# The first expert layer: up products and Gelu beside a routing search with three candidates a round, down products weighted into the tokens

**Profile.** One profiled execution on the slowest core, in us unless ns is written; L12 is line 12 of the kernel. 1 busy time (PEld: TensorE's weight loads), 2 busy tenths in 40 slices (PEclk: granted clock), 3 DMA queues, 4 the chain that ended last, 5 costly groups with the idle time before them and its releaser, 6 DMA issues. The chain is left out here.

```text
span 3062.3 us, 83109 instructions
## 1 busy us (share of the span) xinstructions
PE 2682.0 (88%) x32710; PEld 1612.8 (53%) x32710; DVE 2023.6 (66%) x6463; ACT 1451.6 (47%) x2240; POOL 1367.4 (45%) x1210
## 2 busy tenths in 40 slices
PE   4679999999962956999999999999999999997498
PEld 3523333333361643666666666666666666665265
DVE  3468888888745346766766676766766667672655
ACT  2347777777700313554544545445455454443222
POOL 2000000000000003887887887878878878786200
PEclk8779999999955976999999999999999999998699
DMA  5521111111000011000000000000000000001000
GB/s 154 151 70 24 26 21 24 26 24 23 13 28 0 1 49 47 7 18 12 7 18 12 7 25 5 20 12 7 16 14 18 12 7 7 7 4 49 0 0 14
DMA packets 109769, 75.21 MB, mean 25 GB/s; under 512 B 43923, under 2 KB 101723, under 8 KB 108896
## 3 DMA queue, kind: packets, MB, share of 16 engines
q1 hardware_dynamic: 109408, 70.16, 8.3%
HBM read 56.70 MB, written 13.43 MB: 23 GB/s over the span
## 5 line engine op out<-in xcount | busy, mean ns | idle before, releaser
L1443 ACT ACTIVATE a_probs<-psS 128x1024 f32<-128x1024 f32 (+1 forms) x448 | 431.3, 963 | 630.5 <-PE psS L1324 626.2
L628 ACT ACTIVATE a_probs<-psS 128x1024 f32<-128x1024 f32 (+2 forms) x512 | 443.3, 866 | 209.2 <-PE psS L569 209.0
L1760 POOL TENSOR_TENSOR a_acc<-a_acc,a_probs 128x512 f32<-128x512 f32 x320 | 407.0, 1272 | 226.1 <-ACT a_probs L1443 222.9
L1766 POOL MEMSET a_shut<- 128x3328 f16 x1 | 2.9, 2871 | 1091.6 <-POOLq L1125 1091.6
L1347 PE MATMUL psX<-a_probs,a_values 128*64 128x256 f32 x3328 | 445.2, 385 | 1.7 <-issue 0.2
L655 DVE CUSTOM_DVE_ANT_0 a_junk<-psT,a_mask 128x384 f16<-128x384 f32 (+1 forms) x683 | 378.1, 573 | 62.0 <-PE psT L545 42.3
L1762 POOL TENSOR_TENSOR a_acc<-a_acc,a_probs 128x512 f32<-128x512 f32 x320 | 406.8, 1271 | 25.1
L1604 DVE CUSTOM_DVE_ANT_0 a_junk<-psT,a_mask 128x400 f16<-128x400 f32 (+1 forms) x514 | 282.4, 572 | 154.0 <-PE psS L1299 87.7
L1604 DVE CUSTOM_DVE_ANT_0 a_junk<-psS,a_mask 128x400 f16<-128x400 f32 (+1 forms) x510 | 280.5, 572 | 151.0 <-PE psT L1299 88.5
L1347 PEld LDWEIGHTS psX<-a_probs,a_values 128*64 128x64 f32 x3328 | 224.4, 137 | 104.7 <-issue 24.6
L1734 POOL TENSOR_TENSOR a_klo<-a_kt,a_khi 128x400 f16<-128x400 f32 (+1 forms) x256 | 242.5, 947 | 21.8 <-ACT a_khi L1495 21.8
(11 more groups left out here) (331 smaller groups left out, 5662.8 us busy)
## 6 DMA issues: line engine op xcount, KB each, us to landing
a_kd<-p_kst SPq DMA_DIRECT2D x24, 416.0 KB, 3.3
a_wq<-in_wq SPq DMA_DIRECT2D x64, 128.0 KB, 2.1
a_keys<-a_kd SPq DMA_DIRECT2D x96, 75.0 KB
p_ctx<-in_ctx SPq DMA_DIRECT2D x8, 768.0 KB
a_ctx<-in_ctx SPq DMA_DIRECT2D x8, 768.0 KB
a_queries<-a_lowest SPq DMA_DIRECT2D x256, 0.5 KB, 2.0
p_mask_raw<-in_mask_t SPq DMA_DIRECT2D x16, 224.0 KB, 4.6
a_queries<-a_qd SPq DMA_DIRECT2D x64, 52.0 KB
```

The lines of the kernel that those rows point to most:

```text
L628: nc.scalar.activation(dst, src, ACT.Exp).then_inc(exp_done, 1)
L1443: nc.scalar.activation(dst, src, ACT.Exp).then_inc(exp_done, 1)
L1760: nc.gpsimd.tensor_tensor(acc, acc, src[:, :, 0, :], ALU.add).then_inc(sum_step, 1)
```

**Timings so far.**

| what | us |
|---|---|
| time, median of 3 runs (lowest to highest) | 3059.16 (3056.86 to 3059.53) |
| span of the profiled execution | 3062.3 |
| PE busy | 2682.0 (88%) |
| DVE busy | 2023.6 (66%) |
| ACT busy | 1451.6 (47%) |
| normalization of the first experts starts | 885.53 |
| first round of the search starts | 909.30 |
| first up product starts | 996.70 |
| last operation on `x` in this layer ends | 1115.55 |

**Reference program.**

```python
def _layernorm(x, axis=-1, eps=1e-05):
    m = jnp.mean(x, axis=axis, keepdims=True)
    v = jnp.var(x, axis=axis, keepdims=True)
    return (x - m) / jnp.sqrt(v + eps)
...
    def _L0_ffn_ref(x, Wg, W1, W2):                 # x (8, 256, 128), Wg (128, 8), W1 (8, 128, 256), W2 (8, 256, 128)
        B, S, D = x.shape
        E = Wg.shape[1]
        T = B * S
        cap = max(1, T // E)                        # 256
        xt = x.reshape(T, D)
        probs = jax.nn.softmax(xt @ Wg, axis=-1)
        pT = probs.T
        _, top_idx = jax.lax.top_k(pT, cap)
        sel = jnp.zeros((E, T), dtype=bool).at[jnp.arange(E)[:, None], top_idx].set(True)
        masked = jnp.where(sel, pT, -jnp.inf)
        assigned = sel.any(axis=0)
        tok2exp = jnp.where(assigned, jnp.argmax(masked, axis=0), jnp.argmax(pT, axis=0))
        weights = jnp.take_along_axis(probs, tok2exp[:, None], axis=1)[:, 0]
        out = jnp.zeros_like(xt)
        for e in range(E):
            gate = jnp.where(tok2exp == e, weights, 0.0)
            h = jax.nn.gelu(xt @ W1[e], approximate=False) @ W2[e]
            out = out + gate[:, None] * h
        return out.reshape(B, S, D)
...
    x = x + jnp.tanh(g_xattn[0]) * _L0_xattn_ref(_layernorm(x), ...)     # cross attention, 1601 keys
    x = x + jnp.tanh(g_ffn[0]) * _L0_ffn_ref(_layernorm(x), L0_ffn_Wg, L0_ffn_W1, L0_ffn_W2)
    x = x + jnp.tanh(g_xattn[1]) * _L1_xattn_ref(_layernorm(x), ...)     # cross attention, 1601 keys
    x = x + jnp.tanh(g_ffn[1]) * _L1_ffn_ref(_layernorm(x), ...)         # 32 experts, 6 of them for each token
    return x
```

**Modification.** The two blocks become one. The normalization reports each quarter of the tokens, so the turning, the copies and the logits go quarter by quarter. Once the logits are issued, TensorE runs all 64 up products (two for each of 32 units), and ScalarE writes all Gelu results to one large tile `hid`. The search goes on beside it on VectorE: 15 rounds of two bits, each comparing three candidates (384 numbers for each partition in place of 128) and counting them in float16; the product that adds the counts is float16 and stands in TensorE's program after every third up product. The counts of earlier equal values come from four wide additions in place of fifteen narrow ones. The gate carries the layer's factor, and after all up products the down products run through a ring of six PSUM banks, each result being weighted and added straight to `m.x`; `acc` is gone. The loops are unrolled. The diff below shows lines that come in and a few that stay; the code that they stand in for is that of the section before.

```diff
-def ln_vector(nc, dve, m, s, src, dst, done_before):
+def ln_vector(nc, dve, m, s, src, dst, done_before, quarter_done=None):
...
+        if quarter_done is not None and k % 4 == 3:
+            ins.then_inc(quarter_done, 1)
+    if quarter_done is not None:
+        dve.wait_ge(quarter_done, NT // 4)
+        dve.sem_inc(s.ln, 2)
+    else:
+        ins.then_inc(s.ln, 2)
...
+UNITS0 = X0 * TOK // BANK
+ROUNDS0 = 15
+FIRST_COUNT, COUNT_EVERY = 3, 3
...
+    count_after = {FIRST_COUNT + COUNT_EVERY * r: r for r in range(ROUNDS0)}
+    GT_AFTER = FIRST_COUNT + COUNT_EVERY * ROUNDS0 + 1
+    RANK_AFTER = GT_AFTER + 3
...
+        down_banks = [m.psT[0][:, :], m.psT[1][:, :]] + [m.psS[:, i * BANK:(i + 1) * BANK] for i in range(4)]
+        RING = len(down_banks)
...
+        def unit(n):
+            return n // (TOK // BANK), n % (TOK // BANK)
...
+                sp.dma_start(wg[:, :], dram["wg"]).then_inc(wg_loaded, 16)
+                sp.dma_start(w1[:, :, :], dram["w1"].rearrange("e d f -> d e f")).then_inc(loaded, 16)
+                sp.dma_start(w2[:, :, :, :], dram["w2"].rearrange("e (h f) d -> f e h d", f=P)).then_inc(loaded, 16)
...
+                def turn(q):
+                    pe.wait_ge(normed, q + 1)
+                    for k in range(4 * q, 4 * q + 4):
+                        ins = nc.tensor.transpose(m.psS[:, k * P:(k + 1) * P], m.xn[:, k, :], m.ident[:, :])
+                    ins.then_inc(turned, 1)
+                def logits(q):
+                    if q < 3:
+                        pe.wait_ge(xt_taken, q + 1)
+                    else:
+                        pe.wait_ge(xt_last, 1)
+                    for k in range(4 * q, 4 * q + 4):
+                        ins = nc.tensor.matmul(lg[:, k, :], m.xT[:, k * P:(k + 1) * P], wg[:, :], start=True, stop=True)
+                    if q == 3:
+                        ins.then_inc(logits_done, 1)
+                def up(n, h):
+                    e, blk = unit(n)
+                    if n >= 2 and h == 0:
+                        pe.wait_ge(gelu_done, n - 1)
+                    o = (2 * (n % 2) + h) * BANK
+                    ins = nc.tensor.matmul(m.psS[:, o:o + BANK], w1[:, e, h * P:(h + 1) * P],
+                                           m.xT[:, blk * BANK:(blk + 1) * BANK], start=True, stop=True)
+                    if h == 1:
+                        ins.then_inc(hidden, 1)
+                def add_counts(r):
+                    pe.wait_ge(counts, r + 1)
+                    nc.tensor.matmul(m.psO[:, 0:3 * X0], ones16[:, :], count16[:, :, :].rearrange("p j e -> p (j e)"),
+                                     start=True, stop=True).then_inc(counted, 1)
+                def find_ranks():
+                    pe.wait_ge(counts, ROUNDS0 + 2)
+                    eq2 = eq[:, PAD:PAD + NT, :].rearrange("p k e -> p (k e)")
+                    nc.tensor.matmul(m.psT[2][:, 0:NT * X0], m.below[:, :], eq2, start=True, stop=False)
+                    nc.tensor.matmul(m.psT[2][:, 0:NT * X0], m.ones[:, :], before[:, :, :].rearrange("p k e -> p (k e)"),
+                                     start=False, stop=True).then_inc(counted, 1)
+                def down(n):
+                    e, blk = unit(n)
+                    if n < RING:
+                        pe.wait_ge(gelu_done, n + 1 if n < 2 else UNITS0)
+                    else:
+                        pe.wait_ge(added, n - RING + 1)
+                    for k in range(KB):
+                        for h in range(2):
+                            o = blk * BANK + k * P
+                            ins = nc.tensor.matmul(down_banks[n % RING][:, k * P:(k + 1) * P], hid[:, e, h, o:o + P],
+                                                   w2[:, e, h, :], start=(h == 0), stop=(h == 1))
+                    ins.then_inc(out_full, 1)
+                turn(0)
+                turn(1)
+                pe.wait_ge(wg_loaded, 16)
+                logits(0)
+                turn(2)
+                logits(1)
+                turn(3)
+                logits(2)
+                logits(3)
+                pe.wait_ge(loaded, 32)
+                for half in range(2 * UNITS0):
+                    up(half // 2, half % 2)
+                    if half + 1 in count_after:
+                        add_counts(count_after[half + 1])
+                    if half + 1 == GT_AFTER:
+                        add_counts(ROUNDS0)
+                    if half + 1 == RANK_AFTER:
+                        find_ranks()
+                for n in range(UNITS0):
+                    down(n)
...
+                for q in range(3):
+                    act.wait_ge(turned, q + 1)
+                    nc.scalar.copy(m.xT[:, q * BANK:(q + 1) * BANK], m.psS[:, q * BANK:(q + 1) * BANK]).then_inc(xt_taken, 1)
                 act.wait_ge(steps, 2)
                 nc.scalar.activation(probs[:, :, :], probs[:, :, :], ACT.Exp).then_inc(exp_done, 1)
+                for n in range(UNITS0):
+                    e, blk = unit(n)
+                    act.wait_ge(hidden, n + 1)
+                    o = 2 * (n % 2) * BANK
+                    nc.scalar.activation(hid[:, e, :, blk * BANK:(blk + 1) * BANK],
+                                         m.psS[:, o:o + 2 * BANK].rearrange("p (h t) -> p h t", h=2),
+                                         ACT.Gelu).then_inc(gelu_done, 1)
...
+                ln_vector(nc, dve, m, s, m.x, m.xn, 1, normed)
+                dve.wait_ge(turned, 4)
+                nc.vector.tensor_copy(m.xT[:, 3 * BANK:4 * BANK], m.psS[:, 3 * BANK:4 * BANK]).then_inc(xt_last, 1)
...
+                for r in range(ROUNDS0):
+                    step(nc.vector.tensor_tensor(cand[:, :, :], cur[:, :].unsqueeze(1).to_broadcast([P, 4, X0]),
+                                                 bits[:, :].unsqueeze(2).to_broadcast([P, 4, X0]), ALU.bitwise_or))
+                    step(nc.vector.tensor_tensor(ge[:, :, :, :], probs[:, :, :].unsqueeze(2).to_broadcast([P, NT, 3, X0]),
+                                                 candf[:, 1:4, :].unsqueeze(1).to_broadcast([P, NT, 3, X0]), ALU.is_ge))
+                    with nc.allow_low_precision(reason="whole numbers up to 16"):
+                        nc.vector.tensor_reduce(count16[:, :, :].rearrange("p j e -> p (j e)"),
+                                                ge[:, :, :, :].rearrange("p k j e -> p (j e) k"), AX.X,
+                                                ALU.add).then_inc(counts, 1)
+                    step(nc.vector.tensor_scalar(bits[:, :], bits[:, :], 2, None, ALU.logical_shift_right))
+                    dve.wait_ge(counted, r + 1)
+                    step(nc.vector.scalar_tensor_tensor(candf[:, 1:4, :], sums, float(CAP), candf[:, 1:4, :],
+                                                        ALU.is_ge, ALU.mult))
+                    step(nc.vector.tensor_reduce(curf, candf.rearrange("p j e -> p e j"), AX.X, ALU.max))
...
+                step(nc.vector.tensor_tensor(pairs2[:, PAD:PAD + NT, :], shifted(eq, 1), shifted(eq, 2), ALU.add))
+                step(nc.vector.tensor_tensor(fours[:, PAD:PAD + NT, :], shifted(pairs2, 0), shifted(pairs2, 2), ALU.add))
+                step(nc.vector.tensor_tensor(pairs2[:, PAD:PAD + NT, :], shifted(fours, 0), shifted(fours, 4), ALU.add))
+                nc.vector.tensor_tensor(before[:, :, :], shifted(pairs2, 0), shifted(pairs2, 8), ALU.add).then_inc(counts, 1)
...
+                step(nc.vector.scalar_tensor_tensor(m.gate[:, :, :], flag[:, :, :], m.gates[:, 1:2], probs[:, :, :],
+                                                    ALU.mult, ALU.mult))
+                for n in range(UNITS0):
+                    e, blk = unit(n)
+                    dve.wait_ge(out_full, n + 1)
+                    if e > 0:
+                        dve.wait_ge(added, n - TOK // BANK + 1)
                     for k in range(KB):
+                        ins = nc.vector.scalar_tensor_tensor(
+                            m.x[:, blk * KB + k, :], down_banks[n % RING][:, k * P:(k + 1) * P],
+                            m.gate[:, blk * KB + k, e:e + 1], m.x[:, blk * KB + k, :], ALU.mult, ALU.add)
+                    ins.then_inc(added, 1)
+                dve.wait_ge(added, UNITS0)
```

More of the change, by code:

```diff
@@ L103, in ln_vector @@
                                       ALU.subtract, ALU.mult)
-    ins.then_inc(s.ln, 2)
+        if quarter_done is not None and k % 4 == 3:
[5 more added lines that the diff above has]
+        ins.then_inc(s.ln, 2)
     dve.wait_ge(s.ln, base + 6)
@@ L783, in pe_turn_x, with block_experts0 @@
             ins.then_inc(turned, 1)
[L786 to L794, removed]
+UNITS0 = X0 * TOK // BANK
+ROUNDS0 = 15
+FIRST_COUNT, COUNT_EVERY = 3, 3
+def block_experts0(nc, m, s, dram):
+    KB = BANK // P
+    normed, turned, xt_taken, logits_done = (s.sem(f"e0_{n}") for n in ("normed", "turned", "xt_taken", "logits"))
+    exp_done, counts, counted, steps, ready = (s.sem(f"e0_{n}") for n in ("exp", "counts", "counted", "steps", "ready"))
```

(117 more changed lines are left out.)

**After the run.**

| what | before | after |
|---|---|---|
| time, median, us (lowest to highest) | 3059.35 (3056.86 to 3060.48) | 2963.32 (2959.01 to 2966.61) |
| span of the profiled execution, us | 3062.3 | 2964.4 |
| normalization of the layer starts | 885.53 | 883.29 |
| logits end | 907.08 | 899.97 |
| first up product starts | 996.70 | 899.83 |

The account below looks back on a forecast made before the run. TensorE's products were to bound the layer, hiding the search: logits end at about 903, then 112 us products, 3 half-clock start, 5 counts and ranks, 2 last weighting, ending at 1025 against 1115.6; forecast 2968 us, range 2957 to 2988.

Parts of the forecast that it names:

- The search hides behind products that must run anyway: First experts: the 112 us of products stay and the search, 77 us before, runs behind them.
- TensorE sets the pace of a round at about 2.8 us, VectorE alone would need 2.4: Search rounds: three up products take about 2.6 us, pace about 2.8 us; VectorE's operations some 2.4 us.
- The case that VectorE needs 3.2 us a round: Search beside the up products: slower VectorE rounds would give back 9 us of the gain.
- Ranks and gate are ready before the down products: End of the search: 15 rounds with the ranking end before the last up product, so down products find the gate ready.
- 3 us are lost at the start to half clock: First stretch of products: still at half clock, 3 us on top of the 112 us of products.
- 5 us for count products and ranks: TensorE's added work among the products: sixteen count products and the ranks, 5 us.
- 120 were put down: Product phase: 112 us of products, 3 us for the half-clock start, 5 us for count products and ranks.
- 4 us are saved ahead of the products, and the last weighting takes 2 us: Layer's two ends: quarters bring the logits' end from 907.1 to about 903; the last weighting adds 2 us.
- the 90 of the sum: Whole layer: it ends at 1025 against 1115.6 on the old trace's scale, about 90 us less.
- It could be less good if waits keep TensorE at half clock: Up products: waits hold the clock at half through them, 55 us given back, 3023 us.
- the case that was put at 3107 us: Whole layer: count waits keep half clock and both phases double, ending at 1163; slower had chance 0.02.

**Why the prediction was right.**

The prediction was 2968 us with a range of 2957 to 2988; measured were 2963.32 us. The main cause of the gain is that the search no longer stands between the logits and the products: the 89.6 us from the last logits to the first up product in the trace before (907.08 to 996.70, with TensorE busy for 19.7 us of them, at half clock) became nothing, since up products start as the logits end. The layer went from 230.6 to 135.2 us. The 95.3 us between them divide into 89.8 us there, 4.9 us ahead of it (start of the normalization to the end of the logits, 21.6 to 16.7 us), and 0.7 us behind it (first up product to the next stage, 119.4 to 118.7 us).

Point by point:

- *The search hides behind products that must run anyway.* Right, and shown. With 14 of the 15 rounds left out (the result is then another, and only the time counts) the kernel took 2964.13 us, no less than with them, and the layer was 2.2 us shorter. With the search put in front of the products again and all else kept, it took 3002.09 us, 38.8 us more.
- *TensorE sets the pace of a round at about 2.8 us, VectorE alone would need 2.4.* Right: 2.69 us in the changed kernel and 2.45 us where VectorE was left to its own pace. The compare of 384 numbers was put at 0.6 us and took 0.56, the count at 0.75 and took 0.83. The case that VectorE needs 3.2 us a round, with 9 us given back, did not come. The Trainium skill, in "VectorE: DVE Perf Modes", section on the TRN2 errata, gives a float32 addition of two tensors (N+151)/0.96 ns. Carried over to a compare, an estimate by that page is 291 ns for 128 and 557 ns for 384 numbers, and the traces agree: 292 ns before and 558 ns after, where the result is written in float16. The counts, which read with a stride, took 380 ns for 128 numbers and 836 ns for 384, so the larger one lies well above the 557 ns of that form.
- *Ranks and gate are ready before the down products.* Right: the gate was written at 953.9, the first down product ran at 959.5.
- *3 us are lost at the start to half clock.* Right in size: the first three up products take 5.25 us, where later three take 2.6 us. It is no difference to before, where the first up products ran at half clock too.
- *5 us for count products and ranks.* Mis-sized: about 2.4 us. No row stood behind the 5 us. Between two count products the changed kernel shows 2.69 us, and three up products alone take 2.57 us, so a float16 count product costs TensorE 0.12 us; it is 0.18 us long and overlaps with its neighbours, where the float32 one of before took 0.60 us for its pair of records, at half clock. The kernel without 14 of the rounds agrees: its layer is 2.2 us shorter, of which 0.6 us are an earlier rise of the clock, so a round costs about 0.11 us. Products, counts and the slow start together took 117.0 us (899.83 to 1016.84) where 120 were put down.
- *4 us are saved ahead of the products, and the last weighting takes 2 us.* Each was off by almost 1 us to the good side: 4.9 us were saved, and the last weighting ended 1.2 us after the last product. With the 3 us of the point before, that makes 95 us rather than the 90 of the sum.
- *It could be less good if waits keep TensorE at half clock.* This did not happen, here or with waits of 0.46 us added: with a count product after every second up product TensorE stood idle 0.46 us in every 2.455 us, the granted clock was 1.00 in that stretch, and the kernel took 2973.74 us, 10.4 us more. In the trace the layer was 9.0 us longer, and 8.7 us of that are 14 rounds of 2.455 us in place of the 1.83 us that two up products and a count take. So the case that was put at 3107 us, half clock through the whole layer, is not near either. No run with the search beside the products shows longer waits. The Trainium skill, in "TensorE: Matmul & The Clock Gate", section "What's actually happening", says that "the default state is throttled, and activity releases the throttle"; the trace agrees in both directions, with a clock of 0.50 in the search of before (TensorE 17.7 us busy in 76) and 1.00 with the up products beside it.

What the prediction did not say is which part of the change does the work. The parts do not add up. Shortening the search is worth much only while the search stands in front: with the new search in front of the products the kernel took 3002.09 us, 58 us less than the 3060.07 us of the kernel before beside it, of which 40.0 us are the rounds (30 of 2.56 us became 15 of 2.455 us, read in the traces). Hidden, it is worth almost nothing: with 30 rounds of one candidate beside the products the kernel took 2967.51 us, 4.2 us more than with 15 rounds of three, which is not clear of the noise, and its layer was 1.1 us longer. A search of 30 rounds beside the products, with the rest of the change kept, thus gets about 92 of the 96 us. That kernel keeps the float16 count product, the shorter work for the ranks, the early report of each quarter of the tokens and the direct weighting, and none of these was run alone; the 4.9 us that the early report saves are read from the two traces.

**What to carry to other kernels.**

When a chain of small dependent operations stands in front of products that don't need its outcome until their results are weighed, move the products beside it first and shorten the chain afterwards: the chain then costs almost nothing (2 us here) until its round takes longer than the products placed between two of its steps. Choose that number of products from the chain's own pace (2.45 us here, so three products of 0.86 us), because TensorE waits at every step placed too early: two products for each step cost 9 us of the layer. What is owed to such overlap is room: here one large tile for all Gelu results and a ring of six PSUM banks. With 30 rounds the first weighting came 7 us after its down result and TensorE still never waited.

**What the runs showed of the hardware.**

- A VectorE chain can look slower than it is when its partner is busy. The round showed 2.69 us in the changed kernel and 2.455 us both with TensorE idle and with TensorE waiting for it. The difference of 0.23 us is the count product's wait behind up products already issued.
- TensorE kept full clock with gaps of 0.46 us in every 2.455 us (26.1 us busy in 32).
- The rise to full clock does not come at the same place in every run. The first three up products took 5.25 us in the changed kernel, 5.41 us with a count product after every second one, and 4.65 us with 14 rounds left out. Differences of a few tenths of a microsecond between the layers of two traces can be that.
- Three times the candidates cost VectorE less than three times the time: 0.56 for 0.29 us in the compare, 0.83 for 0.38 us in the count, and a round of 2.455 us with the search in front of the products against 2.56 us before. The round before also had a float32 count product (0.60 us for its pair of records, where the float16 one took 0.20) and 0.48 us between its last operation and the first of the next, so its length is not VectorE's operations alone.
